# Fewer semaphore counts, two x buffers, and one reduction for the four corners of a sample tile

**Trace summary.** How to read it: one execution, slowest core, us unless ns; L and a number is a source line. 1 busy time by engine, 2 the same in 40 slices (tenths; PEclk the granted TensorE clock), 3 DMA queues, 4 the chain that set the end, 5 groups by cost and what they waited for, 6 DMA issues and landing times.

```text
span 1181.2 us, 11289 instructions
## 1 busy us (share of the span) xinstructions
PE 880.5 (75%) x3582; PEld 526.4 (45%) x3582; DVE 632.6 (54%) x1269; ACT 486.9 (41%) x942; POOL 788.6 (67%) x1168
## 2 busy tenths in 40 slices
PE   3688988788799979996999799979978844322203
PEld 3565556546465645554555555545533311100000
DVE  5225336725684668567755776676658455212121
ACT  4015237454455545563646364726365523101000
POOL 3000000028887888688878887888788888888882
PEclk9599999899699969998999699969996855555555
DMA  3010010013323342245324422432243333423331
GB/s 146 1 36 1 1 36 1 1 48 65 45 40 59 52 93 41 52 79 66 41 54 91 55 41 54 81 46 43 49 66 42 60 64 39 63 44 63 44 43 34
DMA packets 31403, 58.43 MB, mean 49 GB/s; under 512 B 9696, under 2 KB 18800, under 8 KB 31088
## 3 DMA queue, kind: packets, MB, share of 16 engines
q0 software_dynamic: 18432, 37.79, 22.7%
q1 hardware_dynamic: 12912, 19.92, 5.0%
HBM read 48.88 MB, written 8.79 MB: 49 GB/s over the span
## 4 chain that ended last, share of the span: by engine, by line
PE 47%; POOL 24%; DVE 16%; issue 6%; ACT 4%; DMA 1%; POOLq 0%; DVEq 0%; SPq 0%; ACTq 0%
POOL G L299 19%; PE PD L313 19%; PE PC L451 4%; POOL wt L295 3%; PE PS L554 2%; PE PA L462 2%; PE PA L411 2%; DVE work L985 2%; PE PC L411 2%; DVE G L1080 2%; POOL wq L295 2%; PE PD L369 1%; DVE kvt L865 1%; PE PA L435 1%; PE PC L435 1%
## 5 line engine op out<-in xcount | busy, mean ns | idle before, releaser
L299 POOL DMA_INDIRECT G<-quad_table,ix x288 | 305.0, 1059 | 43.8 <-issue 43.1
L299 POOL DMA_INDIRECT G<-quad_table_odd,ix x288 | 304.3, 1056 | 43.8 <-issue 42.0
L313 PE MATMUL PD<-attn,c 128*128 128x512 f32 x864 | 261.8, 447 | 6.9 <-DVE attn L881 5.3
L295 POOL TENSOR_TENSOR wq<-ay,wt 128x1 f32<-128x1 f32 x288 | 82.8, 288 | 262.2 <-DMA quad_table<-work 256.9
L313 PEld LDWEIGHTS PD<-attn,c 128*128 128x128 f32 x864 | 169.7, 206 | 88.8 <-issue 42.7
L548 PE MATMUL PS<-wt,sm 128*96 128x128 f32 x192 | 39.1, 321 | 140.3 <-DVE sm L1086 140.3
L739 ACT ACTIVATE sT<-PS 96x384 f32<-96x384 f32 x64 | 31.0, 485 | 198.8 <-PE PS L548 198.4
L548 PEld LDWEIGHTS PS<-wt,sm 128*96 128x96 f32 x192 | 23.1, 144 | 171.3 <-issue 166.2
L295 POOL TENSOR_TENSOR wt<-ay,wt 128x1 f32<-128x1 f32 x288 | 84.9, 295 | 20.5 <-DMA quad_table_odd<-work 15.3
L713 ACT ACTIVATE S<-PT,bnb,bns 32x512 f32<-32x512 f32 x64 | 49.5, 773 | 84.0 <-PE PT L512 82.8
L1080 DVE TENSOR_TENSOR G<-G,wt 128x1152 f32<-128x1152 f32 x32 | 43.4, 1355 | 72.0 <-DMA G<-quad_table_odd,ix 71.9
(11 more groups left out here) (219 smaller groups left out, 1534.1 us busy)
## 6 DMA issues: line engine op xcount, KB each, us to landing
G<-quad_table,ix POOLq DMA_INDIRECT x288, 3.5
G<-quad_table_odd,ix POOLq DMA_INDIRECT x288, 3.5
xin<-in_x SPq DMA_DIRECT2D x8, 512.0 KB, 3.7
xres<-in_x SPq DMA_DIRECT2D x8, 512.0 KB, 5.2
out_x<-res SPq DMA_DIRECT2D x8, 512.0 KB, 3.6
quad_table<-work SPq DMA_DIRECT2D x4, 561.0 KB
quad_table_odd<-work SPq DMA_DIRECT2D x4, 561.0 KB
wt<-in_weights SPq DMA_DIRECT2D x1, 1334.0 KB, 6.3
```

The source lines that it names most:

```text
L295: m = nc.gpsimd.tensor_tensor(wq[b % 2][:, t, k, 3:4], ay[b % 2][:, 1, t, k:k + 1], wt1[b % 2][:, t, 2 * k + 1:2 * k + 2], ALU.mult)
L299: pool.indirect_dma_start(G[:, t, k, :], None, tables[b % 2], bass.IndirectOffsetOnAxis(ap=ix[b % 2][:, NT * t + k:NT * t + k + 1], axis=0 ...
L313: m = mm(out, lhsT(i), rhs(j), start=start and n == 0, stop=stop and n == 2)
```

**Starting point.**

| | before |
|---|---|
| median of 3 runs | 1183.23 us (1182.28 to 1189.62) |
| the profiled execution | 1183.06 us, span 1181.2 us |
| TensorE (PE) matmul busy | 880.5 us, 75% |
| VectorE (DVE) busy | 632.6 us, 54% |
| ScalarE (ACT) busy | 486.9 us, 41% |
| GpSimd (POOL) busy | 788.6 us, 67% |
| chain that ended last | PE 47%, POOL 24%, DVE 16%, issue 6%, ACT 4%, DMA 1% |
| q0 (gathers), q1 (direct DMA) | 18432 packets, 22.7%; 12912 packets, 5.0% |

**Reference program.**

```python
return gather(y0, x0) * (wy0 * wx0)[:, None] + gather(y0, x0 + 1) * (wy0 * wx1)[:, None] \
     + gather(y0 + 1, x0) * (wy1 * wx0)[:, None] + gather(y0 + 1, x0 + 1) * (wy1 * wx1)[:, None]
...
samp = _bilinear(h, y, x) * mask[:, None]
out = jnp.einsum('bckhw,ock->bohw', samp, w2.reshape(w2.shape[0], w2.shape[1], 9))
```

**Patch.** It does four things. Where an engine executes several instructions for one consumer, only the last of them raises the semaphore, and the waits are rewritten to match (some consumers wait for a later instruction than before). Pairs of instructions on halves of 512 columns become one on 1024: the exponential, the row maxima (whose combining instruction goes), the sums into `x2` and `x3`, the copy into `mixed`. `x` is loaded once per image, into one of two buffers, and the gated residual reads it from there. And `sample` sums the four corners by one reduction over a rearranged view instead of two additions. In the index computation two instructions are fused.

```diff
-        xin = sb("xin", [128, N])
+        xin = sb("xin", [128, 2, N])
...
-        xres = sb("xres", [128, N])
...
                 if 0 < i < B:
-                    sp.wait_ge(S["xl_sb"], i)
-                    sp.dma_start(xin[:], x[i]).then_inc(S["x_in"], 16)
-                b = i - 1
-                if 0 <= b < B:
-                    if b:
-                        sp.wait_ge(S["x1_sb"], 2 * b)
-                    sp.dma_start(xres[:], x[b]).then_inc(S["xres_in"], 16)
+                    if i >= 2:
+                        sp.wait_ge(S["x1_sb"], 2 * (i - 1))
+                    sp.dma_start(xin[:, i % 2, :], x[i]).then_inc(S[("x_in0", "x_in1")[i % 2]], 16)
...
             def weigh(b, j):
-                if j >= 2:
-                    wait(act, "pv_ps", T * b + j - 1)
-                for half in range(2):
-                    wait(act, "st_ps", 2 * (T * b + j) + half + 1)
-                    a_(rows(E[:, j % 2, :], half), rows(PA, half), ACT.Exp).then_inc(S["e_sb"], 1)
+                wait(act, "st_ps", T * b + j + 1)
+                a_(E[:, j % 2, :], PA[:], ACT.Exp).then_inc(S["e_sb"], 1)
...
             def maxima(b, t):
-                for half in range(2):
-                    wait(dve, "s_ps", 2 * (T * b + t) + half + 1)
-                    v.tensor_reduce(mxh[:, t, half:half + 1], rows((PA, PC)[t % 2], half), AX_X, ALU.max).then_inc(S["mxh_sb"], 1)
+                wait(dve, "s_ps", T * b + t + 1)
+                v.tensor_reduce(mx[:, t:t + 1], (PA, PC)[t % 2][:], AX_X, ALU.max).then_inc(S["mx_sb"], 1)
                 if t == T - 1:
-                    wait(dve, "mxh_sb", 2 * T * (b + 1))
-                    v.tensor_tensor(mx[:], mxh[:, :, 0], mxh[:, :, 1], ALU.max).then_inc(S["mx_sb"], 1)
-                    wait(dve, "mx_sb", b + 1)
+                    wait(dve, "mx_sb", T * (b + 1))
...
             def sample(b, t):
...
                 v.tensor_tensor(Gt, Gt, wq[b % 2][:, t].unsqueeze(3).to_broadcast([128, 9, 4, CB]), ALU.mult).then_inc(S["gw_sb"], 1)
                 wait(dve, "gw_sb", T * b + t + 1)
-                v.tensor_tensor(G[:, t, :, 0:64], G[:, t, :, 0:64], G[:, t, :, 64:128], ALU.add).then_inc(S["g2_sb"], 1)
-                wait(dve, "g2_sb", T * b + t + 1)
                 if t >= 2:
                     wait(dve, "tr_ps", T * b + t - 1)
-                v.tensor_tensor(sm[:, t % 2].rearrange("p (k c) -> p k c", k=9), G[:, t, :, 0:32], G[:, t, :, 32:64],
-                                ALU.add).then_inc(S["sm_sb"], 1)
+                v.tensor_reduce(sm[:, t % 2].rearrange("p (k c) -> p k c", k=9),
+                                G[:, t].rearrange("p k (g c) -> p k c g", g=4), AX_X, ALU.add).then_inc(S["sm_sb"], 1)
```

More of the change, by code:

```diff
@@ L290, in indices @@
                 wait(pool, "ix_sb", b + 1)
-                wait(pool, "wq_sb", 3 * b + 3)
+                wait(pool, "wq_sb", 2 * b + 2)
                 for t in range(T):
@@ L344, in fold @@
                     wait(pe, "kv_sb", b + 1)
-                    wait(pe, "ksum_sb", b + 1)
-                    mm(PD[:, 0:C], kv[:, 1:1 + C], w("rwT"), start=True, stop=True).then_inc(S["m2_ps"], 1)
+                    mm(PD[:, 0:C], kv[:, 1:1 + C], w("rwT"), start=True, stop=True)
                     wait(pe, "vsr_sb", b + 1)
@@ L349, in fold @@
                 else:
-                    wait(pe, "m2_sb", b + 1)
                     wait(pe, "rvr_sb", b + 1)
-                    mm(PD[:, 0:MC], w("qw"), m2[:], start=True, stop=True).then_inc(S["m3_ps"], 1)
+                    mm(PD[:, 0:MC], w("qw"), m2[:], start=True, stop=True)
                     mm(PD[:, HALF:HALF + MC], qbr[:], m2[:], start=True, stop=True).then_inc(S["m3_ps"], 1)
@@ L357, in numerator @@
                     wait(pe, "m3l_sb", b + 1)
-                    wait(pe, "mb_sb", b + 1)
                 if part == 2:
-                    wait(pe, "num_sb", 3 * b + 1)
+                    wait(pe, "num_sb", 2 * b + 1)
                 for n, t in enumerate(PHASES[part]):
@@ L383, in conv1 @@
                         pe.wait_ge(S["wl_sb"], 3)
-                    wait(pe, "ah_sb", 2 * b + 2)
-                    wait(pe, "al_sb", 2 * b + 2)
+                    wait(pe, "al_sb", b + 1)
                 m = dense(c1, part)
-                if part % PARTS == PARTS - 1:
+                if part == 2 * PARTS - 1:
                     m.then_inc(S["c1_ps"], 1)
@@ L391, in conv2 @@
                 if part == 0:
-                    wait(pe, "hh_sb", 2 * b + 2)
-                    wait(pe, "hl_sb", 2 * b + 2)
+                    wait(pe, "hl_sb", b + 1)
                 m = dense(c2, part)
@@ L399, in taps @@
                 i, ps = TAPS[n]
-                wait(pe, "x1h_sb", b + 1)
                 wait(pe, "x1l_sb", b + 1)
                 if n == 0:
-                    wait(pe, "x2_sb", 2 * b)
+                    wait(pe, "x2_sb", b)
                 if n == 2:
@@ L418, in tapsum @@
                 m_out, ps = TAPSUM[n]
-                wait(pe, "Y_sb", 9 * b + 3 * n + 3)
+                wait(pe, "Y_sb", 3 * b + n + 1)
                 if n == 2:
@@ L431, in maxima @@
                     wait(pe, "fl_sb", 2 * b + 2)
+                if t >= 2:
+                    wait(pe, "mx_sb", T * b + t - 1)
                 for half in range(2):
-                    if t >= 2:
-                        wait(pe, "mxh_sb", 2 * (T * b + t) + half - 3)
-                    mm(rows((PA, PC)[t % 2], half), f2[:, 128 * t:128 * (t + 1)], rows(f3, half), start=True, stop=True).then_inc(S["s_ps"], 1)
+                    m = mm(rows((PA, PC)[t % 2], half), f2[:, 128 * t:128 * (t + 1)], rows(f3, half), start=True, stop=True)
+                m.then_inc(S["s_ps"], 1)
             def maxrow(b, _):
@@ L447, in values @@
                 def values(j):
+                    wait(pe, "e_sb", T * b + j + 1)
                     for half in range(2):
-                        wait(pe, "e_sb", 2 * (T * b + j) + half + 1)
                         group = 32 * ((j + 2 * half) % 4)
@@ L452, in values @@
                                rows(E[:, j % 2, :], half), start=j < 4, stop=j >= 4)
-                    m.then_inc(S["pv_ps"], 1)
+                    if j == T - 1:
+                        m.then_inc(S["pv_ps"], 1)
                 if j == 0:
-                    wait(pe, "nmrow_sb", b + 1)
                     wait(pe, "nmlow_sb", b + 1)
                     wait(pe, "f1T_sb", b + 1)
+                if j >= 1:
+                    wait(pe, "e_sb", T * b + j)
                 for half in range(2):
-                    if j >= 1:
-                        wait(pe, "e_sb", 2 * (T * b + j) + half - 1)
-                    mm(rows(PA, half), f3[:, 128 * j:128 * (j + 1)], rows(f2, half), start=True, stop=True).then_inc(S["st_ps"], 1)
+                    m = mm(rows(PA, half), f3[:, 128 * j:128 * (j + 1)], rows(f2, half), start=True, stop=True)
+                m.then_inc(S["st_ps"], 1)
                 if j >= 1:
@@ L477, in attend @@
                         m = nc.tensor.transpose(PC[0:32, 128 * t:128 * (t + 1)], mixT[:, t, :], ident)
-                        if t % 4 == 3:
-                            m.then_inc(S["mix_ps"], 1)
+                    m.then_inc(S["mix_ps"], 1)
                 if part == 2:
+                    wait(pe, "mixed_sb", b + 1)
                     for half in range(2):
-                        wait(pe, "mixed_sb", 2 * b + half + 1)
-                        mm(rows(PA, half), w("coT")[96:128, :], rows(mixed, half), start=True, stop=True).then_inc(S["co_ps"], 1)
+                        m = mm(rows(PA, half), w("coT")[96:128, :], rows(mixed, half), start=True, stop=True)
+                    m.then_inc(S["co_ps"], 1)
             def mean_(b, _):
@@ L504, in scan @@
             def scan(b, _):
-                wait(pe, "yg_sb", 2 * b + 2)
+                wait(pe, "yg_sb", b + 1)
                 mm(PT[:, 0:NP], w("wout"), yg, start=True, stop=True).then_inc(S["z_ps"], 1)
             def hidden(b, half):
-                wait(pe, "x3_sb", 2 * b + 2)
+                wait(pe, "x3_sb", b + 1)
                 if half:
-                    wait(pe, "s4_sb", 8 * b + 4)
+                    wait(pe, "s4_sb", 2 * b + 1)
                 mm(PT[:], w("w1T"), rows(x3[:].rearrange("p a b -> p (a b)"), half), start=True, stop=True).then_inc(S["w1_ps"], 1)
             def offset(b, half):
-                wait(pe, "s4_sb", 8 * b + 8)
+                wait(pe, "s4_sb", 2 * b + 2)
                 if half:
@@ L613, in fold @@
                 if part == 0:
-                    wait(act, "m2_ps", 2 * b + 1)
-                    a_(m2[:, 0:C], PD[:, 0:C], ACT.Copy).then_inc(S["m2_sb"], 1)
-                    wait(act, "m2_ps", 2 * b + 2)
+                    wait(act, "m2_ps", b + 1)
+                    a_(m2[:, 0:C], PD[:, 0:C], ACT.Copy)
                     a_(rvr[:], PD[:, HALF:HALF + C], ACT.Copy).then_inc(S["rvr_sb"], 1)
                 else:
```

(114 more changed lines are left out.)

98 lines of the change are left out of this document (44 added, 54 removed).

**Effect.** Change in run time: +2.3%.

The changed kernel takes 1213.23 us (median of 10 runs, 1208.27 to 1215.45) against 1184.78 us (1182.28 to 1189.93) for the kernel before on the same chip: a ratio of 1.0232 (95% interval 1.0210 to 1.0253), 2.3% slower. The profiled execution took 1213.0 us, its span is 1211.2 us.

A forecast was written before the change was run, and what follows sets the result against it. TensorE, with VectorE in places, bounds some seven periods of about 116 us, then GpSimd the last 327 us. Slower sample tiles and tail add 21.5 us, savings take 4 us: 1201 us, 8 times in 10 between 1183 and 1222.

The forecast's parts named there:

- 2.22 us for the strided one: VectorE's one reduction per sample tile: 1152 elements at 1.80 ns, against 1.22 us for the two additions.
- 1.35 us for a contiguous one: Strongest way to the other side: the sample reduction runs at the contiguous rate, slower tiles vanish, kernel 1178 us.
- the copy of line 1030 with only 0.58 us of slack: VectorE's copy behind four sample tiles, awaited by TensorE's table work; longer tiles would delay it in every period.
- four tiles of 0.97 us less the slack, 3.3 us a period: VectorE's sample tiles before the copy: 3.3 us in each of five periods, 16.5 us in all.
- Forecast were 4.3 us: Per period: 3.3 us from four sample tiles, plus 1 us from a fifth the chain carries in four periods.
- The saved instructions give 4 us: Merged maxima lose 0.15 us each and one combining instruction, waits of about 0.04 us go: 4 us taken off.
- 327 us of GpSimd, which the change doesn't shorten: GpSimd's chain for the last three images, from the table's landing to the last gather: 327 us, unchanged.
- 20.5 us less 4 us saved: Sample tiles: 16.5 us in five periods plus 1 us in four of them; against it 4 us from saved instructions.

**Why the prediction was right in its range, and wrong about where the time goes.**

**The main cause: the one reduction that replaces the two additions of a sample tile reads elements that lie 128 bytes apart.** Forecast were 1201 us (1183 to 1222), measured 1213.2 us, 2.3% slower than before. With the two additions put back alone, and all the rest of the change kept, the kernel took 1189.7 us (ratio 1.0023). The same reduction over adjacent elements took 1.353 us instead of 2.149 us and the kernel 1179.4 us. The forecast had 2.22 us for the strided one (an estimate), from a reduction already in the kernel (1.99 us for 1024 strided elements), and 1.35 us for a contiguous one: both terms held. The Trainium skill, "SBUF — State Buffer", section "Door 1: The DMA port swizzle", says that memory lines are 16 bytes and that each access to a new line pays. The trace agrees: four adjacent fp32 elements per output run at 1.35 us, four that lie 128 bytes apart at 2.15 us. No run here shows where between these two distances the cost begins.

**The step that failed: "the copy of line 1030 with only 0.58 us of slack".** The forecast sent the loss through VectorE's copy `offT`, on which TensorE's table work waits and which stands behind four sample tiles: four tiles of 0.97 us less the slack, 3.3 us a period. In the trace after, the copy still waits 0.96 us for TensorE, and TensorE waits 0.47 us for the copy, as before: this path lost nothing. TensorE is held ahead of it, where it waits for the sums of tiles 0 and 1 to transpose them: 1.9 us instead of 1.05 us at each. TensorE's waits for these sums, from 400 to 850 us (engine line waited for: us in total, times, longest), before and after, with the waits for the copy beside them:

```profile
PE PS L548 <- DVE sm L1086: 9.3, 12, 1.1
...
PE PT L536 <- DVE offT L1030: 1.9, 4, 0.5
```

```profile
PE PS L536 <- DVE sm L1056: 18.9, 11, 1.9
...
PE PT L524 <- DVE offT L1004: 1.4, 3, 0.5
```

The copy's slack is real, but it comes second: when the additions were put back for the tiles 0 and 1 alone, the waits there were 1.05 us again, TensorE waited 1.56 us for the copy, and the kernel was still at 1208.9 us. The four tiles are one chain; shortening half of it moved the wait to the other end.

**The term that was missing: the clock of TensorE.** The forecast counted waiting and no more. Measured from the transposes of tile 1 to the next group of four matmuls on `E` behind the copy, TensorE took 11.8 us (479.25 to 491.08) instead of 8.1 us (463.24 to 471.33). Its wait in this stretch was the same 0.47 us; its granted clock was down to 0.50, 1.2 GHz, from 479 to 483 us and 0.57 from 487 to 491 us, where it had stayed at 1.00. What it did before: a busy time of 2.89 and then 1.50 us in two windows of 4 us, against 2.96 and 2.94 us before the change. When the two waits were worked through with eight short matmuls each, without any use of their result, the four matmuls took 1.05 us again and the kernel 1200.9 us. The waits were as long as ever, and filling them gave back 12 us of the 28 us by the times, 16 us by the ratios (1.0101 and 1.0232). So in this kernel the clock costs more than the longer waits themselves. 1.8 us of waits, 3.7 us of slow matmuls and 0.9 us at a later tile (1.17 us of wait instead of 0.25 us) make 6.4 us in this period; the mean period grew from 116.2 to 122.8 us. Forecast were 4.3 us.

**"The saved instructions give 4 us": they gave nothing.** With the additions back, 96 VectorE and 72 ScalarE instructions fewer and the x loads halved, the kernel took 1189.7 us, 0.2% more than before (interval 0.05 to 0.42%). The period from the second to the sixth image's copy `offT` did fall, from 116.2 to 114.9 us, with the granted clock up from 0.91 to 0.93. But the interval from the first copy to the second grew from 110.1 to 114.8 us, with the granted clock down from 0.89 to 0.85 and TensorE's busy time up from 95.5 to 99.5 us. From the first to the sixth copy both kernels took the same time, 574.8 and 574.5 us. Why the clock is lower in the first interval stays open.

**"327 us of GpSimd, which the change doesn't shorten": it does.** From the start of the sixth image's first gather to that of the last gather it took 326.5 us before and 316.0 us after, and over all eight images 109.2 and 106.7 us an image. Before, a multiplication of GpSimd fell beside VectorE's multiplication of a tile, and the gather behind it beside the tile's first addition (start us, us, instruction; GpSimd's rows, then VectorE's):

```profile
811.68 0.93 POOL L295 TENSOR_TENSOR wq<-ay,wt 128x1 f32<-128x1 f32 x1
812.77 1.45 POOL L299 DMA_INDIRECT G<-quad_table,ix  x1 [0.15 <-issue]
...
811.22 1.35 DVE L1080 TENSOR_TENSOR G<-G,wq 128x1152 f32<-128x1152 f32 x1
812.61 0.76 DVE L1082 TENSOR_TENSOR G<-G 128x576 f32<-128x576 f32 x1
```

After, both fell beside a reduction:

```profile
841.86 0.20 POOL L289 TENSOR_TENSOR wq<-ay,wt 128x1 f32<-128x1 f32 x1
842.21 0.97 POOL L293 DMA_INDIRECT G<-quad_table,ix  x1 [0.15 <-issue]
...
841.03 2.13 DVE L1056 TENSOR_REDUCE sm<-G 128x288 f32<-128x1152 f32 x1
```

VectorE's multiplication and additions, with two inputs from SBUF each, held GpSimd up; the reduction, with one, doesn't. The two rows are typical: before, the 42 gathers that began during a first addition took 1.45 us on average; after, the 112 that began during a reduction took 0.97 us, the longest 0.98 us. VectorE's multiplication is in both kernels and holds GpSimd up in both: GpSimd's multiplications that began beside it took 0.98 and 0.97 us on average. The Trainium skill, "SBUF — State Buffer", section "Who interferes with whom", says so: a VectorE instruction with two SBUF inputs contends with GpSimd reading SBUF, a `tensor_reduce` on this chip never does. The trace agrees for GpSimd's multiplications, 0.93 us beside VectorE's and 0.20 us beside the reduction. For the gathers it goes further than the section, by which a `tensor_tensor` was not seen to stall a DMA that GpSimd issues: here a gather's instruction took 1.45 us instead of 0.97 us beside the first addition.

The other runs bear it out. With the additions back and the rest of the change kept, the last three images took 327.7 us; with the strided reduction alone in the kernel before, 315.9 us; with the reduction over adjacent elements, 316.5 us. The last one, though no shorter than the additions it replaces, made the kernel 1179.4 us instead of 1189.7 us. In the profiles it lost 7.8 us from the first gather to the sixth image's first one (582.1 us instead of 574.3 us) and won 11.2 us in the last three images, where GpSimd's gathers are the chain; the rest of the 10 us between the two times isn't placed. It sums other elements, so it isn't a version to use; it shows what a table with the corners innermost might give, which wasn't tried.

**Why the number still fell into the range.** In part by luck, as two errors had opposite signs. From the first gather to the sixth image's first one the kernel lost 35.6 us (610.6 us instead of 575.1 us), where the forecast had 20.5 us less 4 us saved. From there to the last gather it won 10.5 us, where the forecast had nothing. Another 4.2 us lay ahead of the first gather in this profile; they are not the reduction's, which hasn't run by then, and their cause stays open.

**What to carry to other kernels.**

Price an instruction that replaces several by how its elements lie in memory, and look for a row of the same kernel with such a reading; one strided pass cost more here than two contiguous ones. Then ask which TensorE wait it lengthens first, and what TensorE's clock does behind that wait: here the slow matmuls cost more than the longer wait. And where GpSimd issues gathers beside VectorE, read its rows beside each kind of VectorE instruction: here those with two SBUF inputs lengthened them, and the reduction didn't.

**What the runs showed of the hardware that had not been expected.**

- Eight matmuls of 384 columns without use (1.55 to 1.69 us) before each of two waits made the kernel 1.0 to 1.3% faster, by way of the granted clock: 0.91 instead of 0.88 on average from 245 to 900 us (0.90 in the kernel before the change).
- GpSimd's 128x1 multiplication took 0.20 us or 0.93 us and its gather 0.97 us or 1.45 us, by what VectorE executed meanwhile; the longest gather, beside VectorE's multiplication, took 2.16 us.
- With the same 413 matmuls on TensorE, the interval between the first two copies `offT` took 110.1 us at a granted clock of 0.89 before the change, and 114.8 us at 0.85 with the change but the two additions kept.
